# Biases loaded once, weights ahead of biases in the queues, gate rows and target scores on GpSimd's queue, and a state scan without GpSimd

## The edit

All biases of the plain feed-forwards and all vectors of the dense mixture are loaded in the sort, the first stage, into one tile that stays. The plain feed-forward asks for W1 on SyncE's queue in blocks, for W2 on ScalarE's, and for the gate row on GpSimd's, each with its own semaphore. The expert stage loads the first bias as 64 rows of 128 elements and turns it with one TensorE transpose; the second bias goes behind the first tile's weights. The dense mixture's separate vector stage is merged into the main one, and its gate rows go to GpSimd's queue. The zeros that the L3 mixing layer wrote to memory and read back as biases are replaced by a zero tile. The read of the target scores moves to GpSimd's queue, behind its own scatters. In the state scan ScalarE takes exp(scale*dt) with A as its scale, into four buffers, without GpSimd and without the bound at -1000. To make room, the L3 attention layer gathers into 28 slots where it had 32, and the small copies in the edge sums handle 4 tiles at a time where they did 8.

```diff
-HOT, TB = 12, 8
+HOT, TB = 12, 4
+SMALL = {"L0_mix_b1": 8, "L0_mix_b2": 2, "L1_ffn_b1s": 8, "L1_ffn_b2s": 2, "L2_ffn_b1": 8, "L2_ffn_b2": 2, "L3_gnn_ff1_b": 4,
+         "L3_gnn_ff2_b": 2}
+BN = ["b1", "g1", "be1", "m1", "v1", "b2", "g2", "be2", "m2", "v2", "bo"]
+SMALL.update({"L0_ffn_" + x: 16 for x in BN})
...
@@ ffn @@
-                        sp.dma_start(W1[j][:, :, :], one(w1).rearrange("a (k p) f -> p (a k) f", p=128)).then_inc(loaded[j], 16)
-                        sp.dma_start(W2[j][:, :, :], one(w2).rearrange("a (m p) d -> p (a m) d", p=128)).then_inc(loaded[j], 16)
-                        sp.dma_start(B1[j][:, :], one(b1).rearrange("a (m p) -> p (a m)", p=128)).then_inc(loaded[j], 16)
-                        sp.dma_start(B2[j][:, :], one(b2).rearrange("a (m p) -> p (a m)", p=128)).then_inc(loaded[j], 16)
-                        if gate is not None:
-                            row = one(gate)
-                            sp.dma_start(g_sb[j][:, :], bass.AP(row.tensor, row.offset, [[0, 128], [1, NC]])).then_inc(loaded[j], 16)
+                for k in range(kc):
+                    sp.dma_start(W1[:, k, :], w1[ts(k, 128), :]).then_inc(up_here, 16)
+
+            @block.gpsimd
+            def _(pool):
+                if gate is not None:
+                    row = gate[0:1]
+                    pool.dma_start(g_sb[:, :], bass.AP(row.tensor, row.offset, [[0, 128], [1, NC]])).then_inc(gate_here, 16)
...
             @block.scalar
             def _(act):
+                act.dma_start(W2[:, :, :], w2.rearrange("(m p) d -> p m d", p=128)).then_inc(down_here, 16)
...
@@ experts_ffn @@
-                sp.dma_start(B1[:, :, :], b1.rearrange("e (m p) -> p e m", p=128)).then_inc(bload, 16)
-                sp.dma_start(B2[:, :, :], bass.AP(b2.tensor, b2.offset, [[0, 128], [D, n], [1, D]])).then_inc(bload, 16)
...
                         sp.dma_start(W2[j][:, :, :], w2[ts(e, 1)].rearrange("a (m p) d -> p (a m) d", p=128)).then_inc(loaded[j], 16)
+                        if t == 0:
+                            sp.dma_start(B2[:, :, :], bass.AP(b2.tensor, b2.offset, [[0, 128], [D, n], [1, D]])).then_inc(b2_here, 16)
...
+                pe.wait_ge(b1_here, 16)
+                pe.transpose(G.PS[:, 6, 0:n * MH], b1_rows[:, :], G.ident[0:n * MH, 0:n * MH]).then_inc(b1_turned, 1)
+                pe.wait_ge(b1_done, 1)
...
+                act.dma_start(b1_rows[:, :], b1.rearrange("e (m p) -> (e m) p", p=128)).then_inc(b1_here, 16)
...
@@ bn_ffn @@
-        with nc.Block() as block:
-            @block.sync
-            def _(sp):
-                for j, name in enumerate(vecs):
-                    sp.dma_start(V[:, j, :], I["L0_ffn_" + name].rearrange("e (k p) -> p (e k)", p=128)).then_inc(vload, 16)
...
                         row = G.gate[ts(e, 1)]
-                        sp.dma_start(g_sb[j][:, :], bass.AP(row.tensor, row.offset, [[0, 128], [1, NC]])).then_inc(loaded[j], 16)
+                        pool.dma_start(g_sb[j][:, :], bass.AP(row.tensor, row.offset, [[0, 128], [1, NC]])).then_inc(gate_here[j], 16)
...
-                            pe.wait_ge(loaded[j], (r + 1) * 64)
+                            pe.wait_ge(loaded[j], (r + 1) * 48)
...
@@ mix3 @@
-        one_ffn(nc, G, cat, 4, p("W1"), G.zeros_row, p("W2"), G.zeros_row[0:D], 512, ACT.Relu, q, False)
+        ffn(nc, G, cat, 4, p("W1"), G.zero, p("W2"), G.zero, 512, ACT.Relu, q, base=False)
...
@@ sort_edges @@
+                for name in SMALL:
+                    flat = I[name] if len(I[name].shape) == 1 else I[name].rearrange("e f -> (e f)")
+                    sp.dma_start(G.small(name), blocks(flat)).then_inc(vectors, 16)
...
@@ edge_weights @@
                     pool.indirect_dma_start(d0[:, g, :], None, fill[:, :],
                                             bass.IndirectOffsetOnAxis(ap=G.tile_first[:, g:g + 1], axis=0)).then_inc(dgot, 16)
+                for g in range(CT):
+                    at = g * TT * 128
+                    pool.dma_start(dT[:, g, :, :], fill[at:at + TT * 128, :].rearrange("(t q) h -> t q h", t=TT)).then_inc(dload, 16)
...
-                    if k == 4:
-                        sp.wait_ge(dmoved, 16 * T)
-                        for g in range(CT):
-                            at = g * TT * 128
-                            sp.dma_start(dT[:, g, :, :], fill[at:at + TT * 128, :].rearrange("(t q) h -> t q h", t=TT)).then_inc(dload, 16)
...
@@ state_scan @@
-        ex, dA = [[s.sb(f"{x}{j}", [128, CW]) for j in range(2)] for x in ("ex", "dA")]
+        dA = [s.sb(f"dA{j}", [128, CW]) for j in range(4)]
...
-                            pool.tensor_scalar(ex[k][:, :], dt[:, k, ts(i, CW)], A[:, k, t:t + 1], -1e3, ALU.mult, ALU.max).then_inc(ex_done, 1)
...
-                        act.activation(dA[k][:, :], ex[k][:, :], ACT.Exp).then_inc(dA_done, 1)
+                        act.activation(dA[n % 4][:, :], dt[:, k, ts(i, CW)], ACT.Exp, scale=A[:, k, t:t + 1]).then_inc(dA_done, 1)
...
@@ gnn3 @@
-            gat(nc, G, 4, G.xn, KD, p("gat_w_T"), D, 4, p("gat_b"), acc, 32, eps=1e-16, everywhere=True, room=room)
+            gat(nc, G, 4, G.xn, KD, p("gat_w_T"), D, 4, p("gat_b"), acc, 28, eps=1e-16, everywhere=True, room=room)
```

More of the change, by code:

```diff
@@ L460, in _, with ffn @@
                 sp.wait_ge(stored, 16 * done)
-def ffn(nc, G, src, kc, w1, b1, w2, b2, F, func, out, n_exp, gate, base=None):
+def ffn(nc, G, src, kc, w1, b1, w2, b2, F, func, out, gate=None, base=None):
     MH = F // 128
-    NP = min(2, n_exp)
     with Stage(nc) as s:
[L469 to L473, removed]
+        W1, W2 = s.sb("W1", [128, kc, F]), s.sb("W2", [128, MH, D])
+        g_sb = s.sb("g", [128, NC]) if gate is not None else None
         H = s.sb("H", [128, 4, CW])
         Y = s.sb("Y", [128, KD, CW])
[L476 to L486, removed]
+        up_here, down_here, gate_here = [s.sem(x) for x in ("up_here", "down_here", "gate_here")]
+        up_done, h_done, down_done, y_done, out_done = [s.sem(x) for x in ("up", "h", "down", "y", "out")]
         with nc.Block() as block:
@@ L507, in _ @@
                 pe.sem_inc(down_done, 4)
-                def body(j, c, n, r):
-                    pe.wait_ge(loaded[j], (r + 1) * 16 * n_loads)
+                pe.wait_ge(up_here, 16 * kc)
+                for c in range(NCH):
                     def up(m):
-                        pe.wait_ge(h_done, n * MH + m + 1)
+                        pe.wait_ge(h_done, c * MH + m + 1)
                         for k in range(kc):
-                            mm = pe.matmul(G.PS[:, m % 4, 0:CW], W1[j][:, k, ts(m, 128)], src[:, k, ts(c, CW)],
+                            mm = pe.matmul(G.PS[:, m % 4, 0:CW], W1[:, k, ts(m, 128)], src[:, k, ts(c, CW)],
                                            start=(k == 0), stop=(k == kc - 1))
@@ L518, in down @@
                     def down(m):
-                        pe.wait_ge(h_done, 4 + n * MH + m + 1)
+                        pe.wait_ge(h_done, 4 + c * MH + m + 1)
                         if m == 0:
-                            pe.wait_ge(y_done, n + 1)
+                            pe.wait_ge(y_done, c + 1)
+                        if m == 0 and c == 0:
+                            pe.wait_ge(down_here, 16)
                         for o in range(KD):
-                            mm = pe.matmul(G.PS[:, 4 + o, 0:CW], W2[j][:, m, ts(o, 128)], H[:, m % 4, :],
+                            mm = pe.matmul(G.PS[:, 4 + o, 0:CW], W2[:, m, ts(o, 128)], H[:, m % 4, :],
                                            start=(m == 0), stop=(m == MH - 1))
@@ L531, in body @@
                     down(MH - 1)
-                rounds(pe, body)
             @block.scalar
             def _(act):
+                act.dma_start(W2[:, :, :], w2.rearrange("(m p) d -> p m d", p=128)).then_inc(down_here, 16)
                 act.sem_inc(h_done, 4)
-                def body(j, c, n, r):
-                    act.wait_ge(loaded[j], (r + 1) * 16 * n_loads)
+                for c in range(NCH):
                     for m in range(MH):
[L540 to L543, removed]
+                        act.wait_ge(up_done, c * MH + m + 1)
+                        act.wait_ge(down_done, c * MH + m + 1)
+                        act.activation(H[:, m % 4, :], G.PS[:, m % 4, 0:CW], func, bias=b1[:, m:m + 1]).then_inc(h_done, 1)
             @block.vector
@@ L547, in _ @@
                 v.sem_inc(y_done, 1)
-                def body(j, c, n, r):
-                    v.wait_ge(loaded[j], (r + 1) * 16 * n_loads)
-                    v.wait_ge(down_done, 4 + (n + 1) * MH)
+                if gate is not None:
+                    v.wait_ge(gate_here, 16)
+                for c in range(NCH):
+                    v.wait_ge(down_done, 4 + (c + 1) * MH)
                     for o in range(KD):
                         if gate is not None:
-                            ins = v.scalar_tensor_tensor(out=Y[:, o, :], in0=G.PS[:, 4 + o, 0:CW], scalar=B2[j][:, o:o + 1],
```

(134 more changed lines are left out.)

## What the kernel has to compute

```
x = 3125 x 256, edges (src, dst)
attention layer: a = leaky_relu(s[src] + t[dst], 0.2); w = exp(a - max)
                 out[dst] += w * (x W)[src];  divided by the sum of w
mamba scan:      h = exp(dt * -exp(A_log)) * h + dt * B * x    (16 states per feature)
                 y = sum over states of h * C + D * x
L0 mixture:      x += sum_e gate_e * (Wo_e relu(bn(W2_e relu(bn(W1_e x)))) + bo_e)   (8 dense experts)
L1, L3 experts:  each node is sent to its top 2 (L1) or top 1 (L3) of 8 experts,
                 y = W2 f(W1 x + b1) + b2
five plain FFNs: y = W2 f(W1 x + b1) + b2, width 512 or 1024, one with a gate row per node
```

## Baseline

| what | value |
|---|---|
| median of 3 runs | 10563.72 us (10561.48 to 10575.25) |
| the profiled execution: its own time, its span | 10567.52 us, 10565.8 us |
| TensorE matmul, busy | 6854.3 us, 65% of the span |
| VectorE, busy | 5256.4 us, 50% |
| GpSimd, busy | 3969.1 us, 38% |
| ScalarE, busy | 2737.7 us, 26% |
| DMA packets | 458776, of which 189056 under 512 B |
| data moved | 726.94 MB, mean 69 GB/s, highest of 40 slices 205 GB/s |

### Profiler output for the unedited kernel

The page is one execution under the profiler, slowest core; times in us unless marked ns, Lnnn a source line. Parts: engine busy times, 40 slices in busy tenths (PEclk is TensorE's granted clock), DMA queues, the critical chain, the costliest instruction groups (busy, mean ns, idle before and its releaser), DMA issues. The chain is left out here.

```text
span 10565.8 us, 101377 instructions
## 1 busy us (share of the span) xinstructions
PE 6854.3 (65%) x25810; PEld 3913.1 (37%) x25810; DVE 5256.4 (50%) x12832; ACT 2737.7 (26%) x6230; POOL 3969.1 (38%) x3777
## 2 busy tenths in 40 slices
PE   6817877797587476299556846852737726856756
PEld 5803333343454333266343323331313324323334
DVE  6825742223788455311147656456149838653121
ACT  0100012222476043022124413410122215422211
POOL 2766710001275375200225745710118634730021
PEclk9996678899799676699777667665879968668878
DMA  3203310101475333133123333300000023320022
GB/s 98 68 15 103 104 26 8 37 33 39 118 205 150 105 104 78 42 126 121 36 74 98 105 91 112 105 13 20 13 15 0 1 78 104 106 50 7 7 60 76
DMA packets 458776, 726.94 MB, mean 69 GB/s; under 512 B 189056, under 2 KB 291314, under 8 KB 456169
## 3 DMA queue, kind: packets, MB, share of 16 engines
q0 software_dynamic: 179840, 422.48, 14.9%
q1 hardware_dynamic: 263147, 284.89, 8.7%
q10 hardware_dynamic: 15224, 13.07, 0.4%
HBM read 645.84 MB, written 73.99 MB: 68 GB/s over the span
## 5 line engine op out<-in xcount | busy, mean ns | idle before, releaser
L2301 POOL DMA_INDIRECT R<-table,edges x1248 | 1207.8, 968 | 661.2 <-issue 275.1
L2343 DVE TENSOR_TENSOR acc<-acc,PS 125x256 f32 (+4 forms) x2080 | 883.3, 425 | 897.7 <-PE PS L2362 705.3
L2301 POOL DMA_INDIRECT room<-table,edges x832 | 796.6, 957 | 515.5 <-PE PS L2362 365.0
L2362 PE MATMUL PS<-R,hot 128*125 128x256 f32 (+1 forms) x1664 | 806.5, 595 | 216.3 <-DVE hot L2323 79.2
L2362 PE MATMUL PS<-room,hot 128*125 128x264 f32 (+1 forms) x1664 | 791.1, 580 | 216.8 <-ACT room L2317 105.7
L2122 PE MATMUL PS<-S,hotT 125*128 125x100 bf16 (+1 forms) x6240 | 364.9, 219 | 550.9 <-DVE hotT L2229 538.2
L2323 DVE TENSOR_TENSOR hot<-iota,edges 128x125 f32<-128x125 f32 x2496 | 706.6, 284 | 31.4 <-PEq L67 30.5
L2317 ACT ACTIVATE R<-R,TW 128x128 f32<-128x128 f32 (+1 forms) x1664 | 611.0, 419 | 409.9 <-DMA R<-table,edges 404.3
L2317 ACT ACTIVATE room<-room,TW 128x64 f32<-128x64 f32 x1664 | 478.6, 339 | 505.0 <-DMA room<-table,edges 503.3
L2362 PEld LDWEIGHTS PS<-R,hot 128*125 128x125 f32 x1664 | 361.0, 266 | 660.9 <-DVE hot L2323 465.2
L2362 PEld LDWEIGHTS PS<-room,hot 128*125 128x125 f32 x1664 | 337.4, 254 | 669.5 <-DVE hot L2323 611.0
(11 more groups left out here) (693 smaller groups left out, 12739.2 us busy)
## 6 DMA issues: line engine op xcount, KB each, us to landing
rowb<-slo_row SPq DMA_DIRECT2D x260, 250.0 KB
near<-dst_row SPq DMA_DIRECT2D x98, 256.0 KB
W<-in_L_ffn_W1p SPq DMA_DIRECT2D x24, 1024.0 KB
W<-in_L_ffn_W2p SPq DMA_DIRECT2D x24, 1024.0 KB
R<-table,edges POOLq DMA_INDIRECT x1248, 2.8
W<-in_L_ffn_w SPq DMA_DIRECT2D x18, 1024.0 KB
g<-gate_rows SPq DMA_DIRECT2D x9, 1568.0 KB
room<-table,edges POOLq DMA_INDIRECT x832, 2.8
```

The costliest lines, as they stand in the source:

```text
L2301: pool.indirect_dma_start(self.R[:, u, 0:self.W], None, self.table[:, :], bass.IndirectOffsetOnAxis(ap=self.G.edges[:, g, 0:1], axis=0)).t ...
L2343: v.tensor_tensor(to, to, self.G.PS[0:P, k, 0:self.WH], ALU.add).then_inc(self.put, 1)
L2362: mm = pe.matmul(self.G.PS[0:P, k, 0:self.WH], self.hot[g % HOT][:, :], self.R[:, u, :], start=True, stop=True)
```

## Expected

The prediction took the kernel, where the change acts (mostly stage heads), to be bound by transfers. It summed 105 + 50 + 85 + 85 + 5 - 15 - 35 = 280 us saved, so 10284 us, range 10190 to 10410 us.

## Timing with the edit

New time over old: 0.9858, so faster.

The changed kernel takes 10414.95 us (median; 10410.38 to 10422.57) against 10564.17 us: 149 us less, a ratio of 0.9858 with a 95% interval of 0.9843 to 0.9873. That is faster as forecast, but about half of the 280 us, and just outside the range of 10190 to 10410 us.

The account below looks back on a forecast made before the run.

Parts of the forecast that it names:

- the heads of the stages: Waits for first loads at stage starts: expert stages save some 105 us, dense mixture about 50, plain feed-forwards 85; 240 together.
- target scores: Attention layers: SyncE's queue stands 127.3 us for the scatter, holding back rows and masks VectorE needs; 85 us counted as saved.
- buffers: Edge sums: the smaller buffers cost time, charged at 35 us.
- scan: State scan: VectorE waits only 1.8 us for ScalarE, so taking GpSimd out gains little; 5 us saved.
- sort: First stage: nineteen more element-wise loads, charged at 15 us.
- the 30 us of ScalarE and the 42 us of TensorE: Dense mixture's head: 29.6 us for vectors goes, 41.7 us for weights and gate rows shrinks to about 20; about 50 saved.
- the 16 us that the prediction took for each of these five stages: Plain feed-forwards' heads: estimated 16 us saved in each of five; with the round trip of the zeros, 85 us.
- The way to a slower end that the prediction named: Transfers on GpSimd's queue delay gathers; edge sums return the heads' savings, sort waits some 30 us: 10594 us; slower, chance 0.04.

## Looking back

### Why the prediction was half right

The direction held; the size did not, because the two large terms changed places. The prediction counted 240 us for the heads of the stages (the time until their first weights have landed) and 85 us for the target scores; the traces give 38 and 112 us. That the time still came within 5 us of the range is partly luck: the heads gave 202 us less than counted, and the other four terms (target scores, buffers, scan, sort) together 73 us more. The main cause of the measured 149 us is one move: the read of the attention layers' target scores, which GpSimd scatters to a table in memory, went from SyncE's queue to GpSimd's. Made alone, it took the kernel from 10570.66 to 10456.35 us, 114 us less, and shortened the five edge-weight stages from 982 to 868 us together.

**Target scores: right mechanism, too small.** The prediction said that SyncE's queue stands 127 us for the scatters and holds back rows and masks that VectorE needs, and counted 85 us of it. The runs gave 112 to 114 us. The mechanism was shown from the other side too: with the read left on SyncE's queue and only asked for eight steps later, the wait fell from 127 to 31 us and the kernel was 93 us faster. The prediction had no row for counting only two thirds of the 127 us. The kernel holds rows and masks in four buffers each, so that queue's program runs only a few steps ahead of the loop, which fits that nearly all of its standing reached VectorE.

**Stage heads: the failing step.** The prediction took the engines' waits for first loads, TensorE's of 92, 52, 42 and 36 us and ScalarE's of 30 us, as what the heads cost, and forecast 240 us from them. A wait, as the profile counts it, begins with the engine's own last instruction, not with the request for the data. In the first expert stage 71 of the 92 us lay in the stage before, where GpSimd was scattering rows and TensorE had nothing to do; from the first load asked for to the first matmul it was 16.7 us, and it is 9.9 us now. In the dense mixture the 30 us of ScalarE and the 42 us of TensorE were added, though they largely cover the same time: ScalarE's wait ran from 1903.1 to 1932.7 us, TensorE's from 1905.9 to 1947.6 us. From the first load to the first matmul that head went from 31.2 to 13.7 us. In the plain feed-forward with the longest wait (35.5 us, now 34.8) it went from 5.6 us (9536.4 to 9542.0) to 4.9 us (9394.6 to 9399.6): the rest is time in which ScalarE and VectorE finished the stages before. For the 16 us that the prediction took for each of these five stages it gave no row; all five together gave 9 us. All heads together gave 38 us by the two traces. With the read and the scan put back, the rest of the change was worth 19 us (10551.93 against 10570.66 us): in that trace the heads gave 37 us, of which longer edge sums and edge weights took back some 20.

**Smaller buffers: half of what was charged.** 35 us were charged; the edge sums of the first attention layer lengthened by 9 us and of the last by 8 us, 17 us together. With the scores' read moved alone and the old buffers, both kept their times within 1.3 us; with the new buffers and the read and the scan put back they were 9 and 4 us longer. No run separates the smaller copies from the fewer slots. The way to a slower end that the prediction named, that transfers on GpSimd's queue delay its gathers, did not come: the move alone left the edge sums as they were.

**Sort: no cost.** 15 us were charged for the nineteen added loads; from GpSimd's first to its last instruction the sort took 652.0 us before and 652.4 us after.

**Scan: right that VectorE hardly waited for GpSimd's chain, wrong that it was therefore worth little.** The prediction read VectorE's 1.8 us of waiting for ScalarE and counted 5 us; the stage lost 18 us. Some 10 us of them lay in VectorE's busy time, which the prediction took as fixed: its scan instructions took 1174 ns with GpSimd working beside them and 1135 ns without. Two more were the wait for ScalarE, and six were shorter waits for TensorE (27.4 to 21.3 us), whose cause stays open. With the same GpSimd work put back beside the new scan, and nothing waiting for it, they took 1265 ns, the waits for TensorE were 27.1 us again, and the stage went from 508 to 544 us.

### What to carry to other kernels

A wait at a stage's head is worth at most what lies between the first request of that stage and its end; take the start from the timeline, and never add the waits of two engines without seeing whether they overlap. A queue program that waits for one transfer in the middle of a loop holds back everything that it would ask for behind it: put such a transfer behind the work that it waits for, on the queue of the engine that does it, or ask for it when its data has long landed. An engine that nobody waits for can still lengthen another's instructions, so compare their means with and without it.

### What the runs showed of the hardware

GpSimd's products from and to on-chip memory lengthened VectorE's scans, which read two tiles there: 1135 ns with GpSimd idle, 1174 ns in the kernel before (at most 1612), 1265 ns (at most 1523) with GpSimd's products running beside them and nothing waiting for them. VectorE's product of one such tile with matmul results took 1065 ns without and 1061 ns with them, no difference. The Trainium skill (SBUF — State Buffer, section "SBUF: two separate sides") states that a VectorE instruction with two inputs there and a GpSimd instruction that reads there take turns at one shared pair of ports, and that whoever comes second is blocked for the whole instruction of the other. The traces agree on who is slowed; against the full block they show both running at once. In the run with the products put back, 100 of the 224 scans began with more than 1.2 us of a product still to run and took 1421 ns on average; a block until the product's end would have made each of them over 2.3 us (an estimate: 1.2 us and the shortest scan of 1116 ns). The product beside such a scan was itself lengthened, typically from 1779 to 1975 ns.
